# Layer 2 of a graph network: six overlapping ranges of destinations, and messages handled two chunks at a time

## The chip, the core and the metric

The kernel runs on one core of a Trainium2 chip. The metric is the device time of one execution in microseconds (us). Three runs of the kernel before gave 1502.13, 1502.99 and 1504.08 us, median 1502.99 us. One more execution was recorded by the hardware profiler; it took 1510.57 us, with a span of 1508.8 us from its first to its last instruction.

## The reference

Four graph layers follow each other on 625 nodes with 512 features and 20,000 edges; each adds its result to its input and normalises the rows. The edges are sorted by destination. Only layer 2 is touched:

```python
# x: (625, 512), edge_attr: (20000, 64), src and dst: (20000,), dst sorted
msg  = relu(x[src] + edge_attr @ W_e + b_e)
aggr = segment_sum(msg, dst, 625)
h = (1.0 + eps) * x + aggr
h = silu(bn(h @ W1 + b1, g1, beta1))      # 512 -> 1024, bn over the nodes
h = h @ W2 + b2                           # 1024 -> 512
h = silu(bn(h, g2, beta2))
x = layernorm(x + h)
```

## The kernel before

Every engine has its own instruction stream, and the streams meet at semaphores. There is no scheduler: the order on each engine is the order in which the code is written. `eng.wait_ge(s, v)` makes the next instruction of that engine wait; `done(c)` is the semaphore value at which chunks 0 to c are finished.

The 20,000 edges are cut into 160 chunks (`CH`) of 125 edges. 625 nodes are 5 tiles of 125. Two halves of a number are used where a product has to be exact: a rounded part ("hi") and the rest ("lo"), both in the fast format fp32r. For each chunk layer 2 does the following.

- SyncE (SP) loads the attributes of two chunks at a time into `row_buf` (in the tile `xT`, L1119). ScalarE (ACT) rounds them (`round_attr`, L1290), VectorE (DVE) takes the rest (`rest_of_attr`, L1344); hi and lo stand side by side in `attr2`.
- TensorE (PE) turns the chunk (`turn_attr`, L1181, banks 0 and 1 of PSUM), ACT copies it out to `attr_t` (`keep_attr`, L1295), and PE multiplies it with `w_e_hi` and `w_e_lo` (`edge_product`, L1187 and L1188, banks 2, 3, 6 and 7).
- GpSimd (POOL) gathers the 125 source rows of x + b_e by an indirect DMA (`gather`, L1144) from `x_plus_b_e`, which layer 1 has just stored to memory.
- DVE adds product and source row (`message`, L1351), ACT takes the positive part (`relu`, L1300).
- PE sums the messages by destination: a 0/1 matrix, edges by destinations (`hot_dst`, made by DVE for four chunks at once, L1374), times the messages. Even chunks do that with plain fp32 messages in `msg` (L1201, two passes), odd ones with `msg_hi` (L1203) and `msg_lo` (L1205; the rest is taken by DVE, `rest_of_message`, L1357). The sums of one tile of 125 destinations gather in bank 4 or 5 until its last chunk. A chunk whose 26 possible destinations lie in two tiles is summed twice, once for each (`VISITS`); its second matrix is made alone (L1368). When a tile is done DVE copies it to `agg` (`keep_tile`, L1381).

`msg`, `msg_hi` and `msg_lo` have two halves each, for two chunks of their kind. At step c PE does the edge product of chunk c+3 (`AHEAD`), the turn of chunk c+4 (`TURN_AHEAD`) and the sums of chunk c. ACT does `keep_attr` of c+4, then `relu` of c+3, and every second step `round_attr` of c+6; `relu` waits until DVE has made the message and until the sums of the chunk four before are done:

```python
def relu(c, j):
    act.wait_ge(msg_sum, done(c))
    act.wait_ge(agg_psum, done(c - 4))
```

After the loop DVE forms h = (1+eps)x + agg for all tiles at once (L1442), PE turns it (L524), ACT copies it (L733), and W1 (L1261), the first normalisation, W2 (L1271) and the second follow. PE does all 160 steps in straight code, DVE too, behind a branch; ACT, POOL and SP run loops of eight chunks.

Of the kernel before, what the change touches and what calls it, by code (L numbers as in the profile page):

```python
# [29 lines left out]
HOTS = 12  # L30
# [13 lines left out]
AHEAD = 3  # L44
TURN_AHEAD = AHEAD + 1

# [11 lines left out]
def done(c):  # L58

    return c + 1 + CREDIT  # L60
# [26 lines left out]
VISITS = [(c, t) for c in range(CH) for t in range(NT) if window(c, t * T, t * T + T)]  # L87
VISITS_OF = [[v for v, (cv, t) in enumerate(VISITS) if cv == c] for c in range(CH)]
SLOTS = []
for c, t in VISITS:  # L90
    alone = t != c // TC
    SLOTS.append(STEP + sum(s >= STEP for s in SLOTS) % (HOTS - STEP) if alone else c % STEP)
FREED_BY = [max([c for (c, t), s in zip(VISITS[:v], SLOTS) if s == SLOTS[v]], default=None) for v in range(len(VISITS))]
HOT_ORDER = []
for c in range(CH):
    HOT_ORDER += [v for v in VISITS_OF[c] if SLOTS[v] >= STEP]
    if c % BATCH == 0:
        HOT_ORDER += [v for v, (cv, t) in enumerate(VISITS) if cv // BATCH == c // BATCH and SLOTS[v] < STEP]
TILE_VISITS = [[v for v, (c, tv) in enumerate(VISITS) if tv == t] for t in range(NT)]


def program(nc, x, src, dst, edge_attr, edge_type, edge_weight, p0, p1, p2, p3, out):

    with ExitStack() as ctx:
# [136 lines left out]
        hot_dst2 = place("hot_dst2", [P, HOTS, P], FR, arena_at + 12800)  # L241
        assert 12800 + HOTS * P <= 14500
        agg = view(arena, 14500, [NT, D], T)
        h_t = view(arena, 17100, [KD * N])
        h_tk = view(arena, 17100, [KD, N])
# [9 lines left out]
        attr_t = place("attr_t", [P, 4, P], FR, annex_at + 13056)  # L255
# [5 lines left out]
        eps_c = view(annex, small2 + 80, [1], T)  # L261
# [843 lines left out]
        def sync_l2(sp):  # L1105
# [6 lines left out]
            load_rows(sp, eps_c, p2["eps"], p2_in, T)  # L1112
# [19 lines left out]
        def pool_l2(pool):  # L1132
            g = nc.gpsimd
            pool.wait_ge(xb_stored, 16 * NT)
# [35 lines left out]
        def pe_l2(pe):  # L1170
# [7 lines left out]
            def turn_attr(c, j):  # L1178
                pe.wait_ge(attr_lo, done(c - j % 2 + 1))
                pe.wait_ge(attr_out, done(c - 2))  # L1180
                t_.transpose(PS[:, j % 2, 0:T2].bitcast(FR), attr2[0:T2, j % 4, :], ident_r[0:T2, 0:T2]  # L1181
                             ).then_inc(attr_psum, 1)

            def edge_product(c, j):
                pe.wait_ge(attr_out, done(c))
                pe.wait_ge(msg_sum, done(c - 4))
                t_.matmul(PS[0:T, edge_bank(j), :], attr_t[:, j % 4, 0:T], w_e_hi[:, :], start=True, stop=False)  # L1187
                t_.matmul(PS[0:T, edge_bank(j), :], attr_t[:, j % 4, 0:T], w_e_lo[:, :], start=False, stop=True  # L1188
                          ).then_inc(edge_psum, 1)

            def messages_there(c, j):
                if j % 2 == 0:
# [4 lines left out]
            def sum_messages(j, slot, bank, first, final):  # L1197
# [723 lines left out]
```

## Time and profile before

| | value |
|---|---|
| three runs, median | 1502.99 us |
| profiled execution, time | 1510.57 us |
| its span | 1508.8 us, 19907 instructions |
| PE busy | 1343.2 us, 89% |
| DVE busy | 819.6 us, 54% |
| ACT busy | 556.7 us, 37% |
| POOL busy | 206.2 us, 14% |
| mean granted clock of PE | 0.937 of full speed |
| chain that ended last | PE 80%, DVE 11%, issue 3%, ACT 3%, DMA 2% |

The span holds all four layers one after the other; the loop of layer 2 lies between about 698 and 936 us. Busy shares of the whole span mix stages with different limits, so the stage has to be read alone. A matmul's length in the trace goes up to its modelled end; back to back the next one starts earlier, so the distance between two starts tells the rate, and the end tells when others can use the result. A clock of 1.0 is 2.4 GHz, one of 0.5 is 1.2 GHz.

### The profile page before, as it was taken

The numbers are of one execution on the slowest core, as the hardware profiler recorded it, in microseconds if no ns is written. First come the engines' busy times: TensorE is split into PE (matmuls) and PEld (weight loads), VectorE is DVE, ScalarE is ACT, GpSimd is POOL, SyncE is SP. The second block draws the span as 40 slices with busy tenths as digits, with TensorE's granted clock in tenths as the row PEclk, the third lists the DMA queues.
The fourth block names the chain that finished last, engine by engine and source line by source line (L and its number), as shares of the span: only waits on it lengthen the run. The fifth ranks groups of instructions, "written<-read, shape, count | busy, mean of one in ns | idle before, by whom it ended". The sixth has DMA issues, their size and how long they took to land.

```text
span 1508.8 us, 19907 instructions
## 1 busy us (share of the span) xinstructions
PE 1343.2 (89%) x6498; PEld 981.5 (65%) x6498; DVE 819.6 (54%) x1447; ACT 556.7 (37%) x1175; POOL 206.2 (14%) x238
## 2 busy tenths in 40 slices
PE   4799999999999999746999998995989999898792
PEld 3588778788788888623555554664648875588551
DVE  4899243533434444545888888114447634576414
ACT  1233322322322232104666666234327632475200
POOL 0212100000000000006676674000000000000000
PEclk9899989999999999867999999997999979999797
DMA  3000012111110200406776674012410106001000
GB/s 112 30 2 1 1 35 70 35 64 40 57 47 35 69 35 5 171 24 173 202 201 190 187 198 140 3 53 90 105 67 1 57 1 158 1 1 57 0 0 34
DMA packets 48161, 103.80 MB, mean 69 GB/s; under 512 B 27227, under 2 KB 27355, under 8 KB 43605
## 3 DMA queue, kind: packets, MB, share of 16 engines
q1 hardware_dynamic: 35045, 60.03, 12.8%
q0 software_dynamic: 13040, 42.74, 9.9%
q8 instruction: 50, 0.82, 0.2%
q14 instruction: 26, 0.21, 0.0%
HBM read 92.51 MB, written 2.56 MB: 63 GB/s over the span
## 4 chain that ended last, share of the span: by engine, by line
PE 80%; DVE 11%; issue 3%; ACT 3%; DMA 2%; DVEq 0%; SPq 0%; POOL 0%; POOLq 0%; ACTq 0%; PEldq 0%
PE PS L541 15%; PE PS L695 12%; PE PS L594 7%; PE PS L1557 5%; PE PS L1545 4%; PE PS L1201 4%; PE PS L1571 4%; PE PS L1595 4%; PE PS L1581 3%; DVE arena L1351 2%; PE PS L1271 2%; PE PS L1628 2%; PE PS L1635 2%; PE PS L1261 2%; PE PS L663 2%
## 5 line engine op out<-in xcount | busy, mean ns | idle before, releaser
L1144 POOL DMA_INDIRECT arena<-x_plus_b_e,src_now x163 | 163.6, 1004 | 73.9 <-issue 38.5
L856 DVE TENSOR_TENSOR h_tmp<-PS,b_row 125x512 f32<-125x512 f32 x80 | 55.2, 692 | 172.4 <-PE PS L541 172.4
L541 PE MATMUL PS<-mat_hi,x_hi 128*125 128x512 f32 x340 | 137.2, 403 | 7.9 <-DVE mat_lo L835 4.2
L541 PE MATMUL PS<-mat_lo,x_hi 128*125 128x512 f32 x340 | 136.0, 400 | 0.0
L541 PE MATMUL PS<-mat_hi,x_lo 128*125 128x512 f32 x340 | 135.6, 399 | 0.0
L1351 DVE TENSOR_TENSOR arena<-PS,arena 125x512 f32<-125x512 f32 x163 | 112.2, 689 | 39.8 <-PE PS L1188 37.7
L594 PE MATMUL PS<-keyed,hot_src 125*128 125x286 bf16 (+21 forms) x1215 | 112.5, 245 | 0.0
L594 PEld LDWEIGHTS PS<-keyed,hot_src 125*128 125x128 bf16 x1215 | 94.9, 98 | 19.9 <-issue 1.0
L1201 PE MATMUL PS<-arena,hot_dst 125*125 125x512 f32 x184 | 98.4, 627 | 7.7 <-DVE hot_dst L1374 7.7
L1187 PE MATMUL PS<-w_e_hi,attr_t 128*125 128x512 f32 x163 | 102.1, 627 | 0.0
L1672 ACT ACTIVATE xT<-xT,arena 125x625 f32<-125x625 f32 x80 | 65.5, 819 | 75.1 <-DVE arena L1768 75.1
L1768 DVE CUSTOM_DVE_ANT_0 xT<-PS,pairs 125x625 f32<-125x625 f32 x80 | 64.8, 809 | 41.0 <-PE PS L1571 34.2
L541 PEld LDWEIGHTS PS<-mat_hi,x_hi 128*125 128x125 f32 x340 | 64.3, 189 | 24.5 <-DVE x_lo L886 4.2
L695 PE MATMUL PS<-h_lo_in,here 125*125 125x512 f32 x200 | 79.2, 396 | 0.0
L695 PE MATMUL PS<-h_lo_out,turned 125*125 125x512 f32 x200 | 79.1, 396 | 0.0
L695 PE MATMUL PS<-h_hi_in,here 125*125 125x512 f32 x200 | 79.0, 395 | 0.0
L695 PE MATMUL PS<-h_hi_out,turned 125*125 125x512 f32 x200 | 78.9, 395 | 0.0
L1138 POOL COPY src_now<-src_i 128x8 int32 x20 | 7.0, 349 | 508.1 <-DMA x_plus_b_e<-arena 508.0
L541 PEld LDWEIGHTS PS<-mat_hi,x_lo 128*125 128x125 f32 x340 | 64.3, 189 | 16.8
L541 PEld LDWEIGHTS PS<-mat_lo,x_hi 128*125 128x125 f32 x340 | 64.2, 189 | 15.8
L1545 PE MATMUL PS<-xT,annex 128*128 128x313 f32 (+1 forms) x256 | 67.9, 426 | 1.6 <-ACT xT L1649 1.6
L1300 ACT ACTIVATE arena<-arena 125x512 f32<-125x512 f32 x82 | 51.8, 631 | 45.0 <-DVE arena L1351 45.0
(229 smaller groups left out, 2667.9 us busy)
## 6 DMA issues: line engine op xcount, KB each, us to landing
xT<-in_L_W_rel SPq DMA_DIRECT2D x16, 1024.0 KB, 4.9
annex<-in_L_W SPq DMA_DIRECT2D x3, 2048.0 KB, 13.9
xT<-in_edge_attr SPq DMA_DIRECT2D x83, 62.5 KB
b_row<-in_L_b_rel SPq DMA_DIRECT2D x16, 250.0 KB
arena<-x_plus_b_e,src_now POOLq DMA_INDIRECT x163, 3.9
xN<-in_x SPq DMA_DIRECT2D x2, 1250.0 KB
annex<-in_L_Wq SPq DMA_DIRECT2D x2, 1024.0 KB, 8.3
annex<-in_L_Wk SPq DMA_DIRECT2D x2, 1024.0 KB, 9.3
```

Source lines behind the costliest of these rows:

```text
L541: mm = nc.tensor.matmul(PS[0:T, bank, :], a[:, at:at + T], b[:, k, :], start=(k == 0 and n == 0), stop=(k == KD - 1 and n == 2))
L594: mm = nc.tensor.matmul(PS[:, use % BANKS, (a - lo) * COEF:(z - lo) * COEF], hot_src[:, c % RING, st, :], keyed[:, c % RING, a - base:z - ...
L695: mm = t_.matmul(PS[0:T, t, :], edges, part[:, k, :], start=False, stop=(k == NT - 1 and part is h_lo[side]), skip_group_check=True)
L1144: g.indirect_dma_start(out=x_src[:, j, :], out_offset=None, in_=xb_rows, in_offset=bass.IndirectOffsetOnAxis(ap=src_now[:, half, j:j + 1], ...
L1187: t_.matmul(PS[0:T, edge_bank(j), :], attr_t[:, j % 4, 0:T], w_e_hi[:, :], start=True, stop=False)
L1201: return t_.matmul(PS[0:T, bank, :], hot_dst2[0:T, slot, 0:T].bitcast(F32), msg[0:T, n, :], start=first, stop=final, skip_group_check=True)
L1351: v.tensor_tensor(msg_in[0:T, j % 4, :], PS[0:T, edge_bank(j), :], x_src[0:T, j, :], ALU.add).then_inc(msg_sum, 1)
L1545: mm = t_.matmul(PS[:, use % 8, 0:n], w_qk[w][:, k, m * P:(m + 1) * P], xTk[:, k, at:at + n], start=(k == 0), stop=(k == KD - 1))
L1557: mm = t_.matmul(PS[0:T, use % 8, :], xTk[:, k, t * T:(t + 1) * T], w_vs[w][:, k, :], start=(k == 0), stop=(k == KD - 1))
L1571: mm = t_.matmul(PS[0:T, at // 512, 0:m], q_s[h % 2][:, h // 2, t * T:(t + 1) * T], part[h % 2][:, h // 2 * N + at:h // 2 * N + at + m], s ...
L1672: nc.scalar.activation(probs[:, n % 2, :], scores[:, n % 2, :], ACT.Exp, bias=top[:, n % 4:n % 4 + 1], scale=-1.0, accum_out=denom[:, n % ...
L1768: v.tensor_tensor_reduce(out=scores[:, n % 2, :], in0=two_banks(0, T), in1=pairs_t[:, n % NT, :], scale=-float(HD) ** -0.5, scalar=-3 * FA ...
```

## The change

Destinations: instead of 5 tiles of 125 there are six ranges that begin every 102 (`RW`) destinations and are up to 128 wide. Each chunk has one range that holds all its destinations, so it is summed once. What a range collects beyond its 102 own destinations is passed on to the next one by one more fp32 matmul (`carry`), five in all, put in after six chunks of the range. When a range is done DVE writes (1+eps)x + sums to `agg` (`keep_range`); for that x is laid out by ranges in `x_rows` by ten DMAs on SP's queue. The turns of h are made from the ranges in two halves (`turn_sums`), copied by ACT and DVE, and W1 goes through all its columns for the first 306 nodes, then for the other 319.

Messages: chunks are handled in pairs. `turn_attr` makes two turns into one bank, `keep_attr` copies 2 x 126 columns, `message`, `relu` and `rest_of_message` work on 1024 columns over two banks or both halves of a buffer. Pairs alternate: of every four chunks the first two are summed plain, the next two split. `msg` on one side, `msg_hi` and `msg_lo` on the other now hold one pair each. At the step of an even c PE does the edge products of c+4 and c+5, the turns of c+6 and c+7, and then the sums of c and c+1. Turns and products of chunks beyond the last are left out.

The core of the diff:

```diff
-AHEAD = 3
-TURN_AHEAD = AHEAD + 1
+AHEAD = 4
+HOT_AHEAD = 3
+TURN_AHEAD = 6
+ROUND_AHEAD = 10
+RW = 102
+NR = 6
+CARRY_AFTER = 6
+RANGE_OF = [max(first_dst(c), 0) // RW for c in range(CH)]
+CHUNKS_IN = [[c for c in range(CH) if RANGE_OF[c] == r] for r in range(NR)]
...
@@ SyncE
+            sp.wait_ge(support_psum, 1)
+            for pair in range(STEP // 2):
+                load_pair(pair, 2 * pair * T)
             for t in range(NT):
                 sp.wait_ge(xb_ready, t + 1)
                 sp.dma_start(xb_rows[t * T:(t + 1) * T, :], xb[:, t, :]).then_inc(xb_stored, 16)
+            sp.wait_ge(x_rows_clear, 1)
+            for r, a, z in PIECES:
+                t = a // T
+                sp.dma_start(x_rows[a - r * RW:z - r * RW, r, :], xN[a - t * T:z - t * T, t, :]).then_inc(x_rows_in, 16)
...
@@ TensorE
             def turn_attr(c, j):
-                pe.wait_ge(attr_lo, done(c - j % 2 + 1))
-                pe.wait_ge(attr_out, done(c - 2))
-                t_.transpose(PS[:, j % 2, 0:T2].bitcast(FR), attr2[0:T2, j % 4, :], ident_r[0:T2, 0:T2]
-                             ).then_inc(attr_psum, 1)
+                pe.wait_ge(attr_lo, done(c + 1))
+                pe.wait_ge(attr_out, done(c - 3))
+                for n in range(2):
+                    mm = t_.transpose(PS[:, j // 2 % 2, n * T2:(n + 1) * T2].bitcast(FR), attr2[0:T2, j % 4 + n, :],
+                                      ident_r[0:T2, 0:T2])
+                mm.then_inc(attr_psum, 2)
             def edge_product(c, j):
                 pe.wait_ge(attr_out, done(c))
                 pe.wait_ge(msg_sum, done(c - 4))
...
+            def ahead_in_order(c, j):
+                if j % 2 == 0:
+                    if c + AHEAD < CH:
+                        for n in range(2):
+                            edge_product(c + AHEAD + n, (j + AHEAD + n) % STEP)
...
+                    if c + TURN_AHEAD < CH:
+                        turn_attr(c + TURN_AHEAD, (j + TURN_AHEAD) % STEP)
...
+            def carry(r):
+                pe.wait_ge(range_kept, r)
+                t_.matmul(PS[0:P - RW, 4 + r % 2, :], ident[:, RW:P], agg[:, r - 1, :],
+                          start=False, stop=False, skip_group_check=True)
             def sum_in_order(c, j):
                 messages_there(c, j)
-                for v in VISITS_OF[c]:
...
+                r = RANGE_OF[c]
+                nth = CHUNKS_IN[r].index(c)
+                pe.wait_ge(hot_ready, c + 1)
+                if nth == 0 and r >= 2:
+                    pe.wait_ge(range_kept, r - 1)
+                if nth == CARRY_AFTER and r > 0:
+                    carry(r)
+                sum_messages(j, j, width(r), 4 + r % 2, nth == 0, nth == len(CHUNKS_IN[r]) - 1).then_inc(agg_psum, 1)
...
+                pe.wait_ge(attr_out, done(CH + TURN_AHEAD - 1))
+                pe.wait_ge(msg_sum, done(CH + AHEAD - 1))
+                pe.wait_ge(range_kept, 3)
+                turn_sums(0)
+                pe.wait_ge(range_kept, NR)
+                turn_sums(1)
...
@@ ScalarE
             def keep_attr(c, j):
-                act.wait_ge(attr_psum, done(c))
-                act.wait_ge(edge_psum, done(c - 4))
-                nc.scalar.copy(attr_t[:, j % 4, 0:T2], PS[:, j % 2, 0:T2]).then_inc(attr_out, 1)
+                act.wait_ge(attr_psum, done(c + 1))
+                act.wait_ge(edge_psum, done(c + 1 - STEP))
+                nc.scalar.copy(attr_t[:, j:j + 2, 0:T2], PS[:, j // 2 % 2, 0:2 * T2].rearrange("p (c n) -> p c n", n=T2)
+                               ).then_inc(attr_out, 2)
             def relu(c, j):
-                act.wait_ge(msg_sum, done(c))
-                act.wait_ge(agg_psum, done(c - 4))
-                nc.scalar.activation((msg_hi if j % 2 else msg)[0:T, j // 2 % 2, :], msg_in[0:T, j % 4, :],
-                                     ACT.Relu).then_inc(msg_ready, 1)
+                act.wait_ge(msg_sum, done(c + 1))
+                act.wait_ge(agg_psum, done(c - 3))
+                nc.scalar.activation((msg_hi[0:T, :, :] if j % 4 else msg[0:T, :, :]), msg_in[0:T, j % 4:j % 4 + 2, :],
+                                     ACT.Relu).then_inc(msg_ready, 2)
...
                 for j in range(STEP):
-                    keep_attr(c0 + j + TURN_AHEAD, (j + TURN_AHEAD) % STEP)
-                    relu(c0 + j + AHEAD, (j + AHEAD) % STEP)
                     if j % 2 == 0:
-                        round_attr(c0 + j + 6, (j + 6) % STEP)
-            act_turn(act, 2, h_t)
+                        relu(c0 + j + AHEAD, (j + AHEAD) % STEP)
+                        keep_attr(c0 + j + TURN_AHEAD, (j + TURN_AHEAD) % STEP)
+                    else:
+                        round_attr(c0 + j + ROUND_AHEAD - 1, (j + ROUND_AHEAD - 1) % STEP)
...
@@ VectorE
             def message(c, j):
-                dve.wait_ge(edge_psum, done(c))
-                dve.wait_ge(src_in[j], (c - j) * (16 // STEP) + 16)
-                dve.wait_ge(msg_ready, done(c - 4))
-                v.tensor_tensor(msg_in[0:T, j % 4, :], PS[0:T, edge_bank(j), :], x_src[0:T, j, :], ALU.add).then_inc(msg_sum, 1)
+                dve.wait_ge(edge_psum, done(c + 1))
+                for n in range(2):
+                    dve.wait_ge(src_in[j + n], (c - j) * (16 // STEP) + 16)
+                dve.wait_ge(msg_ready, done(c - 3))
+                if j % 4:
+                    dve.wait_ge(msg_split, done(c - 3))
+                bank = edge_bank(j)
+                v.tensor_tensor(msg_in[0:T, j % 4:j % 4 + 2, :], PS[0:T, bank:bank + 2, :], x_src[0:T, j:j + 2, :],
+                                ALU.add).then_inc(msg_sum, 2)
...
+            def keep_range(r):
+                dve.wait_ge(agg_psum, done(CHUNKS_IN[r][-1]))
+                n = width(r)
+                v.scalar_tensor_tensor(out=agg[0:n, r, :], in0=x_rows[0:n, r, :], scalar=eps_c[0:n, :],
+                                       in1=PS[0:n, 4 + r % 2, :], op0=ALU.mult, op1=ALU.add).then_inc(range_kept, 1)
...
+            dve.wait_ge(eps_ready, 1)
+            dve.wait_ge(x_rows_in, 16 * len(PIECES))
...
             def rests(c, j):
-                if j % 2 == 0:
-                    rest_of_message(c + 1, j + 1)
-                else:
-                    rest_of_attr(c + 5, (j + 5) % STEP)
+                if j % 4 == 0:
+                    rest_of_message(c + 2, j + 2)
+                if j % 2:
+                    rest_of_attr(c + ROUND_AHEAD - 3, (j + ROUND_AHEAD - 3) % STEP)
...
```

First place: ScalarE, the body of its loop over eight chunks, before. L1295 copies a turned chunk out (`keep_attr`), L1300 is the positive part (`relu`), L1290 rounds attributes.

```order
L1295 CAST attr_t_106<-PS 128x126 [waits edge_psum]
L1300 ACTIVATE msg_hi_107<-arena_55 125x512 [waits agg_psum]
L1130 ISA
L1290 CAST attr2_105<-xT_50 125x2x64 [waits attr_psum,rows_in3]
L1293 REGISTER_ALU
L1294 REGISTER_ALU [waits attr_psum]
L1295 CAST attr_t_106<-PS 128x126 [waits edge_psum]
L1300 ACTIVATE arena_55<-arena_55 125x512 [waits agg_psum,msg_sum]
```

The same loop in the changed kernel, where L1391 is `relu`, L1385 `keep_attr` and L1380 `round_attr`:

```order
L1390 REGISTER_ALU [waits msg_sum]
L1391 ACTIVATE arena_55<-arena_55 125x1024 [waits agg_psum]
L1383 REGISTER_ALU
L1384 REGISTER_ALU [waits attr_psum]
L1385 CAST attr_t_106<-PS 128x2x126 [waits edge_psum]
L1172 ISA
L1380 CAST attr2_105<-xT_50 125x2x64 [waits attr_psum,rows_in1]
L1390 REGISTER_ALU [waits msg_sum]
L1391 ACTIVATE msg_hi_107<-arena_55 125x1024 [waits agg_psum]
L1383 REGISTER_ALU
L1385 CAST attr_t_106<-PS 128x2x126 [waits edge_psum,attr_psum]
```

The copy stood ahead of the positive part and now stands behind it, and each works on two chunks. The wait on `agg_psum` is for sums of PE.

Second place: TensorE, the straight code of the loop, before, from the step of chunk 0 on. L1187 and L1188 are the edge product, L1181 the turn, L1201, L1203 and L1205 the sums.

```order
L1187 MATMUL PS<-w_e_hi_103,attr_t_106 125x512 [waits msg_sum,attr_out]
L1188 MATMUL PS<-w_e_lo_104,attr_t_106 125x512
L1181 MATMUL PS<-ident_r_62,attr2_105 128x126 [waits attr_out,attr_lo]
L1201 MATMUL PS<-arena_55,hot_dst2_102 125x512 [waits hot_ready,msg_ready]
L1201 MATMUL PS<-arena_55,hot_dst2_102 125x512 [waits hot_ready]
L1187 MATMUL PS<-w_e_hi_103,attr_t_106 125x512 [waits msg_sum,attr_out]
L1188 MATMUL PS<-w_e_lo_104,attr_t_106 125x512
L1181 MATMUL PS<-ident_r_62,attr2_105 128x126 [waits attr_out,attr_lo]
L1203 MATMUL PS<-msg_hi_107,hot_dst2_102 125x512 [waits hot_ready,msg_split]
L1205 MATMUL PS<-msg_lo_108,hot_dst2_102 125x512
```

The changed kernel at the border of two pairs in the loop (L1234 and L1235 are the product, L1227 the turn, L1248, L1250 and L1252 the sums):

```order
L1227 MATMUL PS<-ident_r_62,attr2_105 128x126
L1248 MATMUL PS<-arena_55,hot_dst2_102 128x512 [waits hot_ready,msg_ready] x2
L1234 MATMUL PS<-w_e_hi_103,attr_t_106 125x512 [waits msg_sum,attr_out]
L1235 MATMUL PS<-w_e_lo_104,attr_t_106 125x512
L1234 MATMUL PS<-w_e_hi_103,attr_t_106 125x512 [waits msg_sum,attr_out]
L1235 MATMUL PS<-w_e_lo_104,attr_t_106 125x512
L1227 MATMUL PS<-ident_r_62,attr2_105 128x126 [waits attr_out,attr_lo]
L1227 MATMUL PS<-ident_r_62,attr2_105 128x126
L1250 MATMUL PS<-msg_hi_107,hot_dst2_102 128x512 [waits hot_ready,msg_split]
L1252 MATMUL PS<-msg_lo_108,hot_dst2_102 128x512
```

Products, turns and sums now alternate by pairs, and the second sum of chunk 0 (its second tile) is gone.

## Rows read from the trace of the kernel before

**Rows 1.** Windows: length, busy us (instructions) of each engine, granted clock, DMA share, GB/s

```profile
700.00:800.00 100.00, 98.64 (x358) 55.10 (x358) 83.28 (x162) 63.82 (x166) 69.63 (x75) 0.99 0.70 196
```

**Rows 2.** Waits, 700 to 930 us: who waited for whom, total us, times, longest

```profile
PEld PS L1187 <- ACT attr_t L1295: 36.3, 126, 0.4
PEld PS L1181 <- DVE attr L1344: 27.3, 68, 0.6
```

**Rows 3.** Timeline of two chunks: start, length, engine, line [idle before <-releaser]

```profile
718.98 1.09 PE L1201 MATMUL PS<-arena,hot_dst 125*125 125x512 f32 x2
...
719.18 0.27 ACT L1295 CAST attr_t<-PS 128x126 fp32r<-128x126 f32 x1
...
719.45 0.63 ACT L1300 ACTIVATE msg_hi<-arena 125x512 fp32r<-125x512 f32 x1
719.49 0.18 PEld L1187 LDWEIGHTS PS<-w_e_hi,attr_t 128*125 128x125 f32 x1 [0.26 <-ACT attr_t L1295]
...
719.98 0.28 ACT L1290 CAST attr<-xT 125x128 fp32r<-125x128 f32 x1
...
720.14 0.40 PE L1188 MATMUL PS<-w_e_lo,attr_t 128*125 128x512 f32 x1
...
720.38 0.23 PE L1181 MATMUL PS<-ident_r,attr 126*128 126x126 f32 x1
...
720.44 0.45 PE L1203 MATMUL PS<-msg_hi,hot_dst 125*125 125x512 f32 x1
...
720.58 0.69 DVE L1351 TENSOR_TENSOR arena<-PS,arena 125x512 f32<-125x512 f32 x1 [0.56 <-PE PS L1188]
...
720.72 0.40 PE L1205 MATMUL PS<-msg_lo,hot_dst 125*125 125x512 f32 x1
...
720.96 0.50 PE L1187 MATMUL PS<-w_e_hi,attr_t 128*125 128x512 f32 x1
...
721.29 0.40 PE L1188 MATMUL PS<-w_e_lo,attr_t 128*125 128x512 f32 x1
...
721.64 1.09 PE L1201 MATMUL PS<-arena,hot_dst 125*125 125x512 f32 x2
```

**Rows 4.** Lines by form: count, busy us, mean ns; durations at different widths

```profile
L1300 ACT ACTIVATE msg_hi<-arena 125x512 fp32r<-125x512 f32 x81 | 51.2, 632 | 24.6 <-DVE arena L1351 23.2
L776 ACT CAST here<-counts 126x3125 fp32r x7 | 19.6, 2807 | 58.2 <-PE PS L695 58.2
...
L1351 DVE TENSOR_TENSOR arena<-PS,arena 125x512 f32<-125x512 f32 x163 | 112.2, 689 | 39.8 <-PE PS L1188 37.7 <-DMA arena<-x_plus_b_e,src_now 1.0
L1761 DVE TENSOR_TENSOR xN<-xN,wadj 125x2560 f32<-125x2560 f32 x2 | 5.6, 2824 | 0.1
...
L1144 POOL DMA_INDIRECT arena<-x_plus_b_e,src_now x163 | 163.6, 1004 | 73.9 <-issue 38.5
L1201 PE MATMUL PS<-arena,hot_dst 125*125 125x512 f32 x184 | 98.4, 627 | 7.7 <-DVE hot_dst L1374 7.7
```

**Rows 5.** Chain that ended last, 664 to 700 us: start, us, what

```profile
673.69 9.47 DMA x_plus_b_e<-arena
...
693.21 3.92 issue
...
697.96 2.04 PE PS L1201 x2
```

**Rows 6.** Timeline of the loop's end

```profile
935.88 0.39 PE L1205 MATMUL PS<-msg_lo,hot_dst 125*125 125x512 f32 x1
...
940.63 3.83 PE L524 MATMUL PS<-ident,arena 125*128 125x125 f32 x20 [4.36 <-DVE arena L1442]
...
945.18 1.06 PE L1261 MATMUL PS<-arena,annex 128*128 128x313 f32 x3 [0.72 <-ACT arena L733]
```

**Rows 7.** Windows in which PE is busy for part of the time

```profile
655.00:660.00 5.00, 3.79 (x9) 1.29 (x7) 3.91 (x6) 0.00 (x0) 0.00 (x0) 1.00 0.00 0
1115.00:1120.00 5.00, 2.90 (x12) 2.50 (x13) 2.66 (x5) 1.88 (x5) 0.00 (x0) 0.78 0.22 86
```

More of the change, by code:

```diff
@@ L86, with width, own, same_range @@
 LAST_GROUP = [max(g for g in range(GROUPS) if c in GROUP_CHUNKS[g]) for c in range(CH)]
[L87 to L99, printed above, removed]
+RANGE_OF = [max(first_dst(c), 0) // RW for c in range(CH)]
+CHUNKS_IN = [[c for c in range(CH) if RANGE_OF[c] == r] for r in range(NR)]
+def width(r):
+    return min(P, N - r * RW)
+def own(r):
+    return RW if r < NR - 1 else N - r * RW
+HALVES2 = ((0, 3 * RW), (3 * RW, N - 3 * RW))
+assert all(first_dst(c) + WIN <= RANGE_OF[c] * RW + P for c in range(CH)) and own(NR - 1) <= P
+assert all(len(chunks) > CARRY_AFTER for chunks in CHUNKS_IN)
+def same_range(c):
+    runs = []
+    for n in range(c, c + BATCH):
+        if runs and RANGE_OF[n] == RANGE_OF[runs[-1][0]]:
+            runs[-1][1] += 1
+        else:
+            runs.append([n, 1])
+    return runs
+def pieces(r):
+    cuts = [r * RW] + [t * T for t in range(NT) if r * RW < t * T < r * RW + own(r)] + [r * RW + own(r)]
+    return [(a, z) for a, z in zip(cuts, cuts[1:])]
+PIECES = [(r, a, z) for r in range(NR) for a, z in pieces(r)]
 def program(nc, x, src, dst, edge_attr, edge_type, edge_weight, p0, p1, p2, p3, out):
@@ L1265, in pe_l2 @@
             for m in range(KD):
-                for at, n in HALVES:
+                for at, n in HALVES2:
                     pe.wait_ge(z_out, use - 7)
@@ L1306, in act_l2 @@
             round_attr(4, 4)
-            for c in range(TURN_AHEAD):
-                keep_attr(c, c)
-            for c in range(AHEAD):
+            keep_attr(0, 0)
+            round_attr(6, 6)
+            keep_attr(2, 2)
+            round_attr(8, 0)
+            keep_attr(4, 4)
+            for c in range(0, AHEAD, 2):
                 relu(c, c)
@@ L1442, in dve_l2 @@
-            v.scalar_tensor_tensor(out=agg, in0=xN[0:T, :, :], scalar=eps_c, in1=agg, op0=ALU.mult,
-                                   op1=ALU.add).then_inc(h_ready, 1)
+            for half, (at, n) in enumerate(HALVES2):
+                dve.wait_ge(h_psum, half + 1)
+                for k in range(1, KD, 2):
+                    v.tensor_copy(h_tk[:, k, at:at + n], PS[:, 4 * half + k, 0:n]).then_inc(h_out_dve, 1)
+            for j in range(AHEAD):
+                dve.wait_ge(src_in[j], CH * (16 // STEP) + 16)
```

247 lines of the change are left out of this document (135 added, 112 removed).

## The prediction

> **What bounds the kernel now.** I looked first at the windows of the loop of layer 2, because the shares of the whole span mix four layers. In 100 us of it PE is busy for 98.64 us at a granted clock of 0.99, DVE for 83.28, ACT for 63.82 and POOL for 69.63 [rows 1]: PE bounds the loop. The waits come next: PE's weight loads wait 36.3 us in 126 pieces for ACT's copy of the turned chunk and 27.3 us in 68 pieces for DVE's rest of the attributes [rows 2]. Each piece is at most 0.6 us, and part of it lies under a matmul that still runs, so a busy PE is not a PE at its rate. The timeline gives that rate. The plain sum (two passes, 0.93 us: it starts at 718.98, and the second product matmul, which has 0.23 us of the first ahead of it, at 720.14), the product (0.24 us a matmul, 0.33 for the first one after a wait), the turn (0.06) and the split sum (0.28 and 0.24) make up two chunks [rows 3]. Without waits four chunks need 8 x 0.24 for products, 4 x 0.06 for turns, 2 x 0.93 plain and 2 x 0.52 split: 5.06 us.
>
> The loop, from the first sum at 697.96 to the end of the last at 935.88 + 0.39 = 936.27, takes 238.3 us [rows 5, 6]. The plain sum has 184 instructions, 92 sums where 80 would do [rows 4]; with as many second sums of split chunks, 12 x 0.93 + 12 x 0.52 = 17.4 us go to second tiles. What is left, 220.9 us, is 5.52 us for four chunks: 0.46 us more than the rate.
>
> **What the change removes.** The 17.4 us of second sums go; five carries of 0.93 us come (4.7 us; a plain fp32 product of 512 columns like L1201). The turns and copies are made further ahead, and both waits of [rows 2] would go. If nothing took their place, the loop would be 40 x 5.06 + 4.7 = 207 us. DVE would allow it: with 1024 columns at 689 + 512 x (2824 - 689)/2048 ns = 1.22 us [rows 4], two messages, one rest of messages, and the narrow work that it has today stay near 4.9 us for four chunks.
>
> **What the change adds: a ring of waits.** I then followed the new order of ACT and PE against their waits. `relu` of chunks c+4 and c+5 writes the buffer that chunks c and c+1 used, and since `msg` on one side and `msg_hi` and `msg_lo` on the other now hold one pair each, it waits for the sums of c+1, the last thing that PE does in its step. Behind it in ACT's queue stands `keep_attr` of c+6 and c+7. PE's next instruction behind those sums is the product of c+6, which waits for that copy. So in every pair PE finishes its sums, stands still while ACT does the positive part and the copy, and only then goes on. Queued behind PE's waiting product are the turns and the next sums, for which ACT and DVE wait in turn. Before, the same `relu` waited for a chunk four back out of two buffers of its kind, and the copy stood ahead of it: ACT's copy at 719.18 ends at 719.45, and PE's weight load starts at 719.49, under the plain sum [rows 3].
>
> A sentence on a rule: the Trainium skill ("TensorE: Matmul & The Clock Gate", section "Architectural detail: the array is 16× 32×32, not 1× 128×128") says that PE can only pull weight loads forward and that ACT and DVE take their instructions strictly in order, by which neither the product nor the copy can get round the one ahead. By that rule the ring is closed and the rivals that have it open fall away.
>
> The durations. ACT: 632 ns at 512 columns and 2807 at 3125 give 0.832 ns a column, so 1.06 us for `relu` at 1024 [rows 4]; the next instruction followed a 512-column one after 0.53 us (719.45 to 719.98), so after 0.53 + 0.43 = 0.96 here; the copy of 252 columns takes 0.27 + 126 x 0.832 ns = 0.37. From an end to the one released: PE to DVE 720.54 to 720.58, ACT to PE 719.45 to 719.49, so 0.04 to 0.05 each [rows 3].
>
> A step with plain sums, counted from PE's first weight load: products 0.33 + 3 x 0.24 = 1.05, turns 0.12, first sum 0.93, the second to its end 1.09: 3.19. Then 0.04, `relu` 0.96, the copy 0.37, 0.05: PE goes on at 4.61. The message (products end at 0.81 + 0.40 = 1.21, DVE 1.22, so 2.47) is in time.
> A step with split sums: 1.17, then 0.28 + 0.24 + 0.28 + 0.40: the sums end at 2.37. Here the message is later, at 1.21 + 0.04 + 1.22 = 2.47, so `relu` starts at 2.51, and 0.96 + 0.37 + 0.05 give 3.89. DVE is free for it: rest of messages and matrices follow the message of the step before and end about 0.4 us ahead of this step's start.
> Four chunks: 8.50 us instead of 5.52.
>
> The loop: from the first sum 38 x 8.50 = 323.0, less the 1.17 ahead of it, then a plain step, 4.61. In the split step of chunk 154 the last two pairs have no products, so what counts is `relu` of 158 (2.51 + 1.06), its rest on DVE (0.04 + 1.22) and four matmuls (0.05 + 1.20): 6.08. Together 332.5. The carries stand in front of sums, on the path: 4.7. The first plain sum before took 2.04 us where a later one takes 1.09 [rows 3, 5], as PE came in at the low clock; in the ring that doubles about 2.5 us of work. Sum 339.7, that is 101.4 more than 238.3.
>
> **The edges of the loop.** Ahead of it the loads of attributes come earlier, which saves nothing: the gathers, which need the stored rows at 673.69 + 9.47 = 683.16, are what the first messages wait for [rows 5]. Two messages of two chunks need one gather more than three of one did (1.0 us on POOL, [rows 4]), and the second is 0.53 us longer; DVE then waits for `x_rows`, 1.28 MB on SP's queue behind the stores of the same size, while the gathers run. Its cover is the gathers and the messages; without it DVE, and behind it the matrices and first sums, wait up to another 9.5 us, as long as the stores took. From 0 to 9.5 I take 3, near the gather. The branch (3.92 us) stays.
> After the loop, 936.27 to 945.18 is 8.9 us now [rows 6]. The pass of h on DVE goes. PE waits once more for `relu` and copy (0.04 + 0.96 + 0.37 + 0.05 = 1.42), then makes 24 turns at 3.83/20 = 0.19 us [rows 6]: 6.0, with the copies of the first half beside the second. That is 2.9 less. POOL's clearing of `x_rows` and the earlier `eps` lie in idle time; W1 and W2 keep their columns.
>
> Sum: +101.4 + 3 - 2.9 = +101.5 us. On the profiled execution's 1510.6 us that is 1612 us; that execution is 7.6 us above the median of the runs, so on the median of 1503.0 it is 1604 us. What a measurement of this kernel can tell from no change is about 0.2%, 3 us.
>
> **The rivals.**
> *The clock falls too.* In the ring PE works 5.06 of 8.50 us, 60%. A stretch with 3.79 of 5 us busy kept the full clock of 2.4 GHz; one with 2.90 of 5 had a mean of 0.78, part of it at 1.2 GHz [rows 7]. The loop lies near the second, though that one held a gap of over 2 us and these are about 1.5. At a mean of 0.78, 44% of the time is at half speed, and PE's part of it (some two thirds) loses half: 0.44 x 0.65 x 0.5 = 0.14, so 8.50 becomes 9.9 us for four chunks, +56: 1660 us. By the Trainium skill (the same page, section "HAM oscillation — how this bites in real kernels") a loop that waits in every pass can fall to the low clock in each of them; no row here shows such a loop.
> *The ring is open.* If the copy reached PE without the sums (or the positive part did not wait for the pair's own buffer), the loop would be the 207 us: 207 - 238.3 + 3 - 2.9 = -31, 1472 us. For it speaks that every wait that the rows show would be gone; against it that the order of both engines is fixed in the rows of code above.
> *Half a ring.* Only one kind of step waits, say because DVE's or ACT's work of the other falls under PE's: 5.06 + 1.6 = 6.7 us for four chunks, 40 x 6.7 + 4.7 = 273, +35: 1538 us. Nothing in the code makes the two kinds differ so.
>
> **How the numbers follow.** The ring at the full clock 68%, with a fallen clock 20%, half a ring 7%, an open ring 5%. The likeliest one's own range: 0.12 us either way for each of 78 steps (relu from 0.9 to 1.1, releases) is 10 us, the start -3 to +6: 1590 to 1622 us. The range that holds 8 in 10 takes in the fallen clock: 1588 to 1668 us. Faster by over 0.2% is the open ring, 0.04, with 0.01 for no difference between it and the half; slower 0.95.
>
> **What would show it.** In the profile after: PE's first product matmul of each pair (L1234) or its weight load waiting for ACT's copy (L1385) about 1.5 us, some 78 times, over 100 us in all; `relu` (L1391) waiting for the plain sums (L1248) in one step and for DVE's message (L1454) in the next; four chunks in 8.5 us; PE's busy share in the loop near 60%, and POOL, DVE and the DMAs with more idle time than before. The clock in the loop decides the first rival. Wrong would be: PE above 90% busy in the loop, waits for the copy far shorter than 1 us, or the first sum after 707 us.

## The result, and the profile after

The changed kernel took 1636.37 us in the median (1633.57 to 1640.82, 4 runs) against 1502.56 (1501.75 to 1504.08, 4 runs): ratio 1.0884, 95% interval 1.0859 to 1.0909. Its profiled execution took 1636.95 us with a span of 1635.1 us, 126.3 more than the span before. Forecast were 1604 us and a range of 1588 to 1668, which was that wide to take in a fallen clock; 1636 lies outside the 1590 to 1622 us of the likeliest case.

First the windows of the loop (length, busy time of PE, PEld, DVE, ACT and POOL, granted clock, DMA share, GB/s), to be read against [rows 1]:

```profile
700.00:800.00 100.00, 61.60 (x202) 34.03 (x202) 47.25 (x63) 32.20 (x63) 39.38 (x44) 0.89 0.43 116
800.00:820.00 20.00, 14.10 (x40) 7.94 (x40) 9.16 (x12) 5.64 (x13) 8.01 (x9) 0.83 0.44 119
840.00:860.00 20.00, 12.50 (x44) 6.72 (x45) 9.75 (x13) 7.36 (x15) 9.16 (x10) 1.00 0.45 119
900.00:1000.00 100.00, 65.33 (x225) 35.85 (x226) 51.75 (x69) 33.53 (x68) 46.25 (x52) 0.97 0.49 133
```

PE is busy for 62 to 71% instead of 98.64% (the highest share where its clock is low), and every other engine has more idle time too: no engine is the bound. What they wait for, from 705 to 1045 us (total, times, longest), where [rows 2] stood before:

```profile
PEld PS L1234 <- ACT attr_t L1385: 197.9, 74, 34.7
POOL arena L1189 <- DVE arena L1454: 175.1, 72, 18.5
...
PE PS L1234 <- ACT attr_t L1385: 148.4, 74, 34.0
ACT arena L1391 <- PE PS L1248: 132.1, 37, 5.7
ACT msg_hi L1391 <- DVE arena L1454: 82.3, 33, 2.5
ACT attr L1380 <- DMA xT<-in_edge_attr: 37.1, 1, 37.1
```

This is the ring in three rows: PE's product (L1234) waits for the copy (L1385), 1.57 us each without the longest, which is the start; the copy stands behind `relu` (L1391), and that waits for PE's plain sums (L1248) in one kind of step and for the message (L1454) in the other. One turn of it, from the timeline (start, length, and in brackets the idle time before and its releaser):

```profile
1039.11 0.50 PE L1234 MATMUL PS<-w_e_hi,attr_t 128*125 128x512 f32 x1 [1.64 <-ACT attr_t L1385]
...
1040.27 1.94 PE L1248 MATMUL PS<-arena,hot_dst 125*115 125x512 f32 x4
...
1042.30 1.06 ACT L1391 ACTIVATE arena<-arena 125x1024 f32<-125x1024 f32 x1 [3.04 <-PE PS L1248]
...
1043.27 0.35 ACT L1385 CAST attr_t<-PS 128x252 fp32r<-128x252 f32 x1
...
1043.67 0.50 PE L1234 MATMUL PS<-w_e_hi,attr_t 128*125 128x512 f32 x1 [1.47 <-ACT attr_t L1385]
...
1044.96 1.23 DVE L1454 TENSOR_TENSOR arena<-PS,arena 125x1024 f32<-125x1024 f32 x1 [1.46 <-issue]
...
1046.36 1.06 ACT L1391 ACTIVATE msg_hi<-arena 125x1024 fp32r<-125x1024 f32 x1 [2.54 <-DVE arena L1454]
...
1047.72 0.50 PE L1234 MATMUL PS<-w_e_hi,attr_t 128*125 128x512 f32 x1 [1.74 <-ACT attr_t L1385]
```

The plain step took 1043.67 - 1039.11 = 4.56 us (forecast 4.61), the split step after it 4.05 (3.89), four chunks 8.61 (8.50). Some steps were longer. Sums of four matmuls at two places:

```profile
802.27 2.80 PE L1248 MATMUL PS<-arena,hot_dst 125*128 125x512 f32 x4
...
812.49 2.81 PE L1248 MATMUL PS<-arena,hot_dst 125*128 125x512 f32 x4
```

They are 10.22 us apart, and take 2.80 us where those at 1040.27 take 1.94: here PE was at 1.2 GHz for a part of each plain step, which the mean of 0.83 for these 20 us shows. The edges of the loop, from the timelines of SP, ACT, DVE and PE, with one row of the chain that ended last (the landing of the last `x_rows` transfer, `arena<-xN`):

```profile
664.35 4.36 SPq L1156 DMA_DIRECT2D x_plus_b_e<-arena  x5
668.75 23.61 SPq L1160 DMA_DIRECT2D arena<-xN  x10
691.61 13.68 DMA arena<-xN
692.76 12.63 SPq L1148 DMA_DIRECT2D xT<-in_edge_attr  x4
...
705.89 0.30 ACT L1380 CAST attr<-xT 125x128 fp32r<-125x128 f32 x1 [37.09 <-DMA xT<-in_edge_attr]
...
709.12 0.69 DVE L1471 TENSOR_TENSOR hot_dst<-node_f,dst_c 125x512 fp32r<-125x512 f32 x1 [17.08 <-issue]
...
709.96 2.90 PE L1248 MATMUL PS<-arena,hot_dst 125*128 125x512 f32 x3 [1.17 <-DVE hot_dst L1471]
...
1067.11 0.40 PE L1252 MATMUL PS<-msg_lo,hot_dst 125*115 125x512 f32 x1
1069.00 2.37 PE L1307 MATMUL PS<-ident,arena 102*128 102x102 f32 x24 [1.49 <-ACT attr_t L1385]
1071.31 2.04 PE L1351 MATMUL PS<-arena,annex 128*128 128x306 f32 x7
```

The first sum comes at 709.96 instead of 697.96 [rows 5], 12.0 later. But the profiled execution of before was late ahead of layer 2 already. There the stores of x + b_e, from which layer 2 gathers, are issued from 670.06 on:

```profile
670.06 4.34 SPq L1115 DMA_DIRECT2D x_plus_b_e<-arena  x5
```

That is 5.7 us later than here. In the code ahead of them, between 637 and 650 us, PE ran at a granted clock of 0.50, and at 1.00 in the changed kernel; e10, the kernel before with another edit, issues them at 663.89. So from the first store to the first sum it is 45.6 us instead of 27.9, 17.7 more, and the 5.7 have nothing to do with the change. The loop runs to 1067.51: 357.5 us instead of 238.3, 119.2 more. From its end to W1 it is 3.8 us instead of 8.9 [rows 6], 5.1 less. -5.7 + 17.7 + 119.2 - 5.1 = 126.1 of the 126.3.

### The profile page after: what moved, and what is told of

It is laid out like the page before. It is cut to its first block, busy times and chain, and to the rows that moved or that the text cites. A ratio compares the mean times of both kernels' runs of the same rounds, so it can differ in the third digit from the quotient of the medians.

```text
span 1635.1 us, 19259 instructions
## 1 busy us (share of the span) xinstructions
PE 1337.6 (82%) x6454; PEld 973.4 (60%) x6454; DVE 802.4 (49%) x1309; ACT 522.6 (32%) x1014; POOL 206.5 (13%) x240
## 4 chain that ended last, share of the span: by engine, by line
PE 74%; issue 9%; DVE 8%; ACT 3%; DMA 2%; SPq 2%; ACTq 1%; DVEq 0%; PEldq 0%
PE PS L574 14%; PE PS L728 11%; PE PS L627 6%; PE PS L1248 5%; PE PS L1654 4%; PE PS L1666 4%; PE PS L1680 3%; PE PS L1704 3%; DVE arena L1454 3%; PE PS L1690 3%; PE PS L1361 2%; PE PS L1737 2%; PE PS L1744 2%; PE PS L1351 2%; PE PS L1234 2%
## 5 line engine op out<-in xcount | busy, mean ns | idle before, releaser
L1234 PE MATMUL PS<-w_e_hi,attr_t 128*125 128x512 f32 x160 | 75.1, 470 | 154.7 <-ACT attr_t L1385 154.7
L1454 DVE TENSOR_TENSOR arena<-PS,arena 125x1024 f32<-125x1024 f32 x80 | 98.0, 1225 | 192.4 <-issue 171.8
L1234 PEld LDWEIGHTS PS<-w_e_hi,attr_t 128*125 128x125 f32 x160 | 31.2, 195 | 211.1 <-ACT attr_t L1385 206.8
L1248 PE MATMUL PS<-arena,hot_dst 125*128 125x512 f32 (+1 forms) x160 | 87.8, 675 | 2.0 <-DVE hot_dst L1471 1.2
L1391 ACT ACTIVATE arena<-arena 125x1024 f32<-125x1024 f32 x41 | 43.3, 1057 | 139.1 <-PE PS L1248 139.1
L1391 ACT ACTIVATE msg_hi<-arena 125x1024 fp32r<-125x1024 f32 x41 | 43.3, 1056 | 100.8 <-DVE arena L1454 87.3
```

Source lines behind the costliest of these rows:

```text
L1234: t_.matmul(PS[0:T, edge_bank(j), :], attr_t[:, j, 0:T], w_e_hi[:, :], start=True, stop=False)
L1248: return t_.matmul(PS[0:n, bank, :], hot_dst2[0:T, slot, 0:n].bitcast(F32), msg[0:T, half, :], start=first, stop=final, skip_group_check=True)
L1391: nc.scalar.activation((msg_hi[0:T, :, :] if j % 4 else msg[0:T, :, :]), msg_in[0:T, j % 4:j % 4 + 2, :], ACT.Relu).then_inc(msg_ready, 2)
L1454: v.tensor_tensor(msg_in[0:T, j % 4:j % 4 + 2, :], PS[0:T, bank:bank + 2, :], x_src[0:T, j:j + 2, :], ALU.add).then_inc(msg_sum, 2)
```

## The experiments

Times are medians, each with its ratio to the kernel before that ran beside it. A first group takes the changed kernel and takes one cause away.

**e1_copy_first**: the ring, opened by exchanging two lines of ACT's loop.

```diff
-                        relu(c0 + j + AHEAD, (j + AHEAD) % STEP)
                         keep_attr(c0 + j + TURN_AHEAD, (j + TURN_AHEAD) % STEP)
+                        relu(c0 + j + AHEAD, (j + AHEAD) % STEP)
```

> Only the order of ScalarE's two operations in a pair is turned round: the copy of the turned chunks (keep_attr) now stands ahead of the positive part (relu). If the ring of waits over ScalarE's queue is what costs the time, the product no longer waits for the sums of its own step, four chunks go from 8.6 us towards 5.1 to 5.5, the loop from 357.5 to about 210 to 225 us, and the time is 1475 to 1505 us, at or below the kernel before. If the wide operations themselves, or VectorE, cost the time, four chunks stay above 7 us and the time above 1580 us.

1515.03 us, 1.0064 (1.0043 to 1.0086): 121 us come back through one order. Four chunks take 5.6 us instead of 8.6:

```profile
748.39 1.95 PE L1248 MATMUL PS<-arena,hot_dst 125*128 125x512 f32 x4
754.01 1.95 PE L1248 MATMUL PS<-arena,hot_dst 125*128 125x512 f32 x4
```

The ring is the cause. The time is 10 us above the expectation; the late start is still in it (first sum at 707.39), and e7 takes up the rest.

**e2_two_buffers**: order kept, a second pair of buffers for `msg`, `msg_hi` and `msg_lo`.

```diff
-                act.wait_ge(agg_psum, done(c - 3))
+                act.wait_ge(agg_psum, done(c - 7))
```

> msg, msg_hi and msg_lo get two pairs each (relu waits for the sums of the pair of its kind before, done long ago); the order on ScalarE stays. If the single buffer is the only link of the ring, the time falls as far as in the first experiment, to 1475 to 1505 us. If the order is a link by itself, relu still waits for VectorE's message, which is made from this step's own products: every step then takes what the split step takes now, 3.9 us (products to 1.21, message 1.22, relu 0.96, copy 0.37, releases), four chunks 7.8 us, and the time is about 1600 us (1590 to 1610).

1603.27 us, 1.0651 (1.0593 to 1.0709); four chunks take 7.92 to 8.03 us in most steps:

```profile
864.73 1.95 PE L1248 MATMUL PS<-arena,hot_dst 125*128 125x512 f32 x4
872.65 1.95 PE L1248 MATMUL PS<-arena,hot_dst 125*128 125x512 f32 x4
```

A plain step then costs what a split step does: with no wait for PE's sums `relu` still waits for the message of its own step, and the copy still stands behind it. The order on ACT is the link; the single buffer adds some 0.6 us per four chunks.

**e3_x_rows_late**: SP loads the attributes of chunks 8 to 15 ahead of the ten `x_rows` transfers, and DVE waits for these only when the first range is done.

```diff
+            for pair in range(STEP // 2):
+                sp.wait_ge(attr_lo, done(2 * pair + 1))
+                load_pair(pair, (STEP + 2 * pair) * T)
             sp.wait_ge(x_rows_clear, 1)
             for r, a, z in PIECES:
...
             def keep_range(r):
+                if r == 0:
+                    dve.wait_ge(x_rows_in, 16 * len(PIECES))
```

> The loads of attributes for chunks 8 to 15 are issued ahead of the ten transfers of x_rows on SyncE's queue, and VectorE waits for x_rows only before the first range is kept, not before the loop. If the later first sum (709.96 us instead of 697.96) comes from these two waits, it goes back to 697 to 701 us and the time falls by 9 to 13 us, to 1623 to 1628 us. If it comes from slower gathers (the transfers share the DMA engines with them), the first sum stays near 707 to 710 us and the time above 1632 us.

1619.09 us, 1.0768 (1.0726 to 1.0810). The first sum is at 695.07, 14.9 us earlier: the late start was this transfer's, through one wait or both, which this run does not separate. Counted from the first store (663.50) it is 31.6 us; of the 17.7 that the start was longer 3.7 stay. The span fell by 21.1: the loop is 9.5 us shorter too (348.0 us, at a granted clock of 0.98 instead of 0.95), and 3.3 us are lost again behind W1.

**e4_filled**: eight matmuls of 256 columns added ahead of the products of each pair, into columns that nobody reads, so that PE works while it would wait.

```diff
+                    if 0 < c < CH - AHEAD:
+                        for n in range(8):
+                            t_.matmul(PS[0:T, 1 - j // 2 % 2, 256:512], ident_r[:, 0:T], w_e_hi[:, 0:256],
+                                      start=True, stop=True, skip_group_check=True)
```

> Eight more fp32r matmuls of 256 columns stand ahead of the products of each pair, in TensorE's idle time; they write columns of a turn bank that nobody reads. They are about 1.0 us of work in a wait of 1.5 to 1.7 us. If the low clock in parts of the loop costs some 13 us (steps of four chunks at 10.1 us instead of 8.6), the granted clock in the loop becomes 1.0 and the time falls by 8 to 15 us although work is added, to 1621 to 1628 us. If the clock costs nothing there, or the work does not fit into the wait, the time stays at 1636 us or rises by up to 40 us.

1620.48 us, 1.0756 (1.0702 to 1.0810): more work, and 16 us less. Its windows:

```profile
700.00:800.00 100.00, 81.12 (x373) 57.30 (x373) 48.75 (x65) 32.73 (x64) 41.06 (x45) 0.92 0.43 119
800.00:900.00 100.00, 85.68 (x420) 61.47 (x419) 54.71 (x75) 34.80 (x69) 47.40 (x52) 1.00 0.49 136
```

From 800 us to the end of the loop the clock stays at 1.00, and every four chunks without a carry take 8.55 to 8.67. So the clock that fell within the loop cost some 14 us (the difference of the spans is 13.6); the low clock at the loop's start is in both runs.

The second group builds on the first and asks why the ranges and the wide operations, once unhindered, gave no gain.

**e5_ranges_late**: the ranges alone, `x_rows` late. The operations work on single chunks again, with the buffers and the order of the kernel before; of that edit only the numbers are shown.

```diff
-AHEAD = 4
+AHEAD = 3
 HOT_AHEAD = 3
-TURN_AHEAD = 6
-ROUND_AHEAD = 10
+TURN_AHEAD = 4
+ROUND_AHEAD = 6
```

> The ranges alone: chunks handled one by one as in the kernel before, with its buffers and its order, but six overlapping ranges, carries, turns and W1 as in the changed kernel, and the ten x_rows transfers issued after the loads of chunks 8 to 15. My theory: second sums -17.4, carries +4.7, the end of the loop -2 to -5, no ring of waits, so 1483 to 1492 us in the median, four chunks at 5.4 to 5.6 us. Rival: the ranges themselves cost (the carries hold PE, or the starting x_rows still delay the first sum by 10): 1500 or more.

1498.55 us, 0.9968 (0.9950 to 0.9987): faster, by less than expected. W1 begins at 935.13, 10.05 ahead of [rows 6], but 6.8 of these lie ahead of layer 2 (first store at 663.24 instead of 670.06). One stall of 9.0 us lies in this loop: two distances between plain sums of 9.94 and 4.69 us where 2.8 is usual, with this row in it (waits from 700 to 720 us).

```profile
ACT attr L1366 <- DMA xT<-in_edge_attr: 6.9, 1, 6.9
```

Without it the loop would be 231.2 us, 7.1 under the 238.3, where 12.7 had been worked out. The second sums had not cost 17.4: in the kernel before the distances around each of the four borders add up to 3.4 us more than usual, 13.8 in all, as other waits ran beside them; with 4.7 for the carries 9.1 should have gone, near the 7.1. And behind W1 4.9 us are lost against this execution of before, 2.9 of them in a long stage of the last layer, in which nothing was changed and the granted clock was lower. The rows are the windows of that stage, of before and of e5.

```profile
1203.94:1411.22 207.28, 184.75 (x928) 143.32 (x928) 121.96 (x216) 92.23 (x178) 0.00 (x0) 0.92 0.15 42
```

```profile
1195.89:1406.02 210.13, 187.65 (x929) 145.15 (x929) 121.97 (x216) 92.30 (x178) 0.00 (x0) 0.89 0.15 41
```

PE, DVE and ACT do the same work, PE in 2.9 us more. In the changed kernel the stage took 207.1 us, in e7 212.8, and in e11, which differs from e5 in the gathers of layer 2 alone, 204.0. So these 2.9 us cannot be put down to the ranges. What sets the stage's clock was not tried.

**e6_copy_first_late**: e1 and e3 together.

> The changed kernel with keep_attr ahead of relu in ACT's order and with x_rows issued after the loads of chunks 8 to 15. If the two delays add up: 1515 minus 12 to 17, so 1498 to 1503 us, first sum at 695 to 698, four chunks 5.6. Rival: with the earlier start something else is late (loads of the first chunks), and less than 6 us comes back: 1509 or more.

1505.94 us, 1.0007 (0.9982 to 1.0033), 9 less than e1. The gains do not quite add up: the first sum comes 12 us earlier (695.27), but the loop is 6.7 us longer, with two steps of 9.40 and 8.87 us where 5.62 is usual. The next runs point to the gathers.

**e7_all**: e6, with DVE's rests of the attributes ahead of its matrices.

```diff
-                    if c + HOT_AHEAD < CH:
-                        hots(c + HOT_AHEAD)
                     if j % 2 == 0 and c + AHEAD < CH:
                         message(c + AHEAD, (j + AHEAD) % STEP)
...
                     rests(c, j)
+                    if c + HOT_AHEAD < CH:
+                        hots(c + HOT_AHEAD)
```

> As the last, with DVE's two rest_of_attr copies of a pair ahead of its hots. If the 0.46 us per four chunks that PE's turns wait for these copies were what PE lost: 5.15 per four chunks, about 17 us less, 1481 to 1487. Rival: DVE is then late with the hots for the sums instead (its own work is 4.9 us per four chunks), and the time stays within 4 us of the last.

1502.46 us, 0.9986 (0.9963 to 1.0009): my theory fell, the time stays within 4 us. But the rival named DVE, and the waits of e7 (POOL, 720 to 900 us) name something else:

```profile
POOL arena L1192 <- issue: 32.1, 99, 2.2
POOL arena L1192 <- POOL src_now L1186: 11.3, 13, 0.9
POOL arena L1192 <- DVE arena L1457: 5.5, 11, 0.9
```

POOL waits for another engine for 5.5 us of 180. The rest is its own sequence: 123 gathers of 1.055 us, 0.30 between two, and for every eight a copy of indices to `src_now` with a wait behind it. That is 1.46 us a chunk or 5.85 per four chunks: the gathers were the floor. In the same stretch e1 has 4.1 us of such waits and e6 5.7, so they had hardly any room there either.

**e8_all_two_buffers**: e7 with e2's buffers.

> As the last, with two pairs of buffers for msg, msg_hi and msg_lo. Theory: with keep_attr ahead, no engine on the bound waits for these buffers, so the same within 5 us. Rival: ACT's relu still waits for PE's sums of two pairs before (1.4 us, 34 times in the run with keep_attr ahead) and that reaches PE: 10 to 20 us less.

1501.11 us, 0.9989 (0.9969 to 1.0009): no difference, as expected.

**e9_all_pool**: e8 with GpSimd's gathers written out, each with its column of `src_i`.

```diff
-            def take(step, half):
-                pool.wait_ge(msg_sum, done(step * STEP - STEP - 1))
-                g.tensor_copy(src_now[:, half, :], src_i[:, ds(step * STEP, STEP)]).then_inc(src_taken, 1)
-                pool.wait_ge(src_taken, step + 1)
...
-                                         ap=src_now[:, half, j:j + 1], axis=0)
+                                     in_offset=bass.IndirectOffsetOnAxis(ap=src_i[:, at:at + 1], axis=0)
...
+            for c in range(CH + AHEAD):
+                gather(c)
```

> The last kernel (copy first, x_rows late, DVE's copies first, two buffers) with GpSimd's gathers written out one by one, each with its column of src_i as its indices, so that the copies to src_now go (one for every eight gathers, 1.2 to 1.4 us with the wait behind it). Theory: in the last two runs GpSimd had no gap but its own (1.05 us for a gather, 0.30 between two), so the gathers at 1.46 us a chunk or 5.85 per four chunks are the floor of this loop, whatever PE could do. Without the copies 1.27 to 1.30 a chunk: 5.1 to 5.2 per four chunks until PE's own 4.85 and the carries decide, 18 to 26 us less, 1475 to 1483. Rival: PE's waits for DVE are the bound and GpSimd only follows: within 4 us of 1501.

1485.09 us, 0.9883 (0.9863 to 0.9902): 16 less than e8, and faster than both kernels. Its windows:

```profile
720.00:820.00 100.00, 99.44 (x389) 62.16 (x388) 89.21 (x123) 60.92 (x116) 75.79 (x76) 1.00 0.76 223
820.00:900.00 80.00, 78.82 (x312) 49.48 (x311) 69.08 (x95) 47.43 (x91) 61.62 (x60) 1.00 0.76 219
```

PE is at 99%, and two plain sums are one rate apart:

```profile
791.32 1.95 PE L1242 MATMUL PS<-arena,hot_dst 125*128 125x512 f32 x4
796.33 1.95 PE L1242 MATMUL PS<-arena,hot_dst 125*128 125x512 f32 x4
```

5.01 us for four chunks: the 5.06 of the prediction's rate without waits. The Trainium skill ("DMA: Bandwidth & Descriptors", section "Issuing engine by pattern") sends indirect transfers to GpSimd. The gathers stayed on that engine here, and what could go was its other work: 16 us went with the copies, their waits and the engine's loop. From 720 to 900 us POOL waits for DVE for only 3.9 us, so it is close to its own limit still. The run also has a stall as e5 has, 13.91 us for one step, and its stage of the last layer takes 211.8 us.

**e10_before_pool**: the kernel before with the same edit.

> The kernel before with the same edit to GpSimd's gathers alone. Its GpSimd waits for DVE 20.5 us of 180, so PE is its bound: theory, within 5 us of 1504. Rival: its loop runs at 1.49 us a chunk, hardly above the 1.46 of the gathers, so the gathers bound it too, and 10 to 25 us go.

1505.82 us, 1.0007 (0.9989 to 1.0025): no difference. Where PE is the bound, as it is here, gathers that could run faster are worth nothing.

**e11_ranges_pool**: e5 with the same edit.

> The ranges alone with the same edit. Its GpSimd waits for DVE 18.8 us of 180, so at most 5 us less than 1498. Rival: the gathers took what the ranges should have given (1498 where 1483 to 1492 was expected), and it comes to 1483 to 1490 now.

1498.04 us, 0.9959 (0.9943 to 0.9976): as e5. The gathers are not what kept the ranges from more.

**e12_spread**: e9, with one `x_rows` transfer behind the loads of each of SP's steps 2 to 11.

```diff
+            for step in range(2, CH // STEP):
...
+                if step - 2 < len(PIECES):
+                    r, a, z = PIECES[step - 2]
...
-                dve.wait_ge(x_rows_in, 16 * len(PIECES))
+                dve.wait_ge(x_rows_in[r], 16 * len(pieces(r)))
```

> The kernel with GpSimd's gathers written out and all that came before it, and the ten x_rows transfers spread: one behind the loads of each of SP's steps 2 to 11, and each carry waits only for its own range's. In the run before one step of four chunks took 13.91 us where its neighbours take 5.0, with ScalarE waiting 7.0 us for a load of edge rows that stood behind all ten in SP's queue. Theory: that stall was the x_rows transfers' and goes, 7 to 9 us less: 1476 to 1478. Rival: the loads wait for the same transfers later in the loop, one by one, or the stall is the gathers' and not theirs: 1482 or more.

1485.24 us, 0.9885 (0.9856 to 0.9913): no gain, the theory fell. The stall moved: two steps of 7.41 and 12.71 us now lie between 727 and 748, and again ACT waits for one load. The rows are of SP's and ACT's timelines.

```profile
727.18 5.75 SPq L1148 DMA_DIRECT2D xT<-in_edge_attr  x1
...
740.84 0.30 ACT L1374 CAST attr<-xT 125x128 fp32r<-125x128 f32 x1 [5.31 <-DMA xT<-in_edge_attr]
```

The issue of one load held SP for 5.75 us, where 0.26 is usual, and that of another for 5.12; the longest in the kernel before is 3.0. One `x_rows` transfer, issued at 722.40, stands ahead of them, so the stall does not need ten in one row. What holds SP there stays open.

## Why the prediction was right, and which terms were mis-sized

- **The ring**: right in its place, its links and its price. Forecast were 78 waits of 1.5 us; between 705 and 1045 us there are 74, of 148.4 us together, and without the one of 34.0 (the start) 1.57 each. Steps of 4.56 and 4.05 stand against 4.61 and 3.89; four chunks at full clock take 8.55 to 8.64 against 8.50, which over the loop is about 4 us. e1 takes it away and 121 us go. The durations taken from narrower and wider rows [rows 4] held: `relu` 1.057 us for 1.06, the message 1.225 for 1.22, the copy 0.35 for 0.37.
- **The start** was the first mis-sized term: +3 was taken, from bounds of 0 to 9.5. It is +12.0 between the two profiles, so that the first sum fell behind the 707 us named as a sign of error, and +17.7 from the first store on. The wait that was priced is the one that ended last: the first sum waits 1.17 us for `hot_dst`, which DVE makes behind its wait for `x_rows`. Its bound was wrong. It took the transfers to be as quick as the stores of the same size (9.47 us, [rows 5]). But the ten take SP from 668.75 to 692.36 for the issue alone, where the five stores take 4.36, and the last has landed at 705.29, 36.5 us after the first was issued. A second wait was not in the sum: the transfers stand ahead of the loads of chunks 8 to 15, for which ACT waits 37.09 us in `round_attr`, with copies and `relu` queued behind it. PE's products came at 706.51 for that reason, so this queue alone would have held the first sum to about 708.8 us (an estimate: 709.96 less the 1.17). Of a moved step the DMAs were counted, but not what stands behind them on SP. e3 takes both waits away: 14.9 us come back, and the 3.7 that stay are near the 3 that were taken.
- **The clock** was the second. The likeliest case had it full except for a cold start of 2.5 us, the rival had it at 0.78 throughout, at +56 us. It fell here and there: windows of 0.83 and of 1.00 lie side by side, and e4 prices it at some 14 us, a quarter of the rival. Not either-or: PE's idle pieces were nearly the same, 1.46 to 1.74 us, in steps at the full clock and in steps where it fell. The Trainium skill ("TensorE: Matmul & The Clock Gate", section "A second HAM failure mode: psum-queue depth-cycling") tells of a kernel whose many short idle pieces between groups of matmuls made the clock go back and forth; by that rule the clock of this loop would go back and forth too, and the trace agrees, with 0.83 and 1.00 in windows side by side.
- **The loop** in sum: 357.5 forecast as 339.7. Of the 17.8 us some 14 are the clock's, about 4 the steps'.
- **The tail**: -5.1 for -2.9. The 24 turns took 2.37 us, 0.10 each; 0.19 had been taken from turns that followed a wait of 4.36 us [rows 6] and ran at a mean granted clock of 0.59; the 24 had 1.00.
- **From profile to median**: 7.6 us had been taken off because the profiled execution of before lay that far above its median; most of that is its late arrival at layer 2, 5.7 us by the comparison above. The changed kernel's lies 0.6 above. The profiles differ by 126.4 us, the medians by 133.8. With the start counted from the first store this step holds, but for 7.0 - 5.7 = 1.3 us.
- Together: (17.7 - 3) + 17.8 - 2.2 + 1.3 = 31.6 of the 32.4 by which 1604 missed. The start and the clock make up most of it: the ring was foreseen, but the distance to 1604 came from terms beside it, and the range took it in because it had been widened for a clock at 0.78 throughout, which did not come. That part is luck.
- **The open ring** (1472 us) was priced too low as well. With the order right and nothing else, e1 is at 1515. A part of that is the late start; for the rest, the sum of 5.06 per four chunks had asked DVE whether it allows it, but not POOL. The row was there: 163 gathers of 1.004 us [rows 4], and [rows 1] shows POOL busy for 69.63 us of 100 without the 0.30 between two gathers and the copies of indices.

## What to carry to other kernels

Before operations are made wider or moved ahead, follow each engine's order against its buffers: an operation that waits for the engine that it feeds must stand behind, not ahead of, the one that this engine needs next; one exchange of two lines was worth 121 us here. When PE's work is cut, ask every other engine for its own rate, gaps between its instructions included, since the next floor may lie close by (here the gathers, 5.85 against 5.01 us per four chunks). Price a DMA that is put into a queue by how long its issue holds the queue, for what stands behind it as well as for who reads its result. And before two traces are subtracted, see whether both reach the changed part at the same time: here 5.7 us of a difference lay ahead of it.

## What the runs showed of the hardware that was not expected

- Added work made a kernel faster: 16 matmuls of 256 columns per four chunks in PE's idle time kept the granted clock at 1.00, and 16 us went.
- Ten transfers from SBUF to SBUF, 1.28 MB in rows of 2 KB, held SP's queue for 23.61 us and took 36.5 us to land; five stores of the same size to memory were issued in 4.36 us.
- A stage of the last layer that no edit touched took between 204.0 us (e11) and 213.4 (e6) for the same work, at granted clocks of 0.93 and 0.88. So single traces differ by some us behind the changed part: in e9 W1 starts 32.9 us earlier than before, 9.2 of them ahead of layer 2, and the span is 27.9 shorter.
